# A causal attention and mixture layer on 8 cores: block 0 moves to another core, and the first loads are asked for ahead of the branch by place

## What was changed

Block 0 leaves the list of place 0 (30 blocks left, still K and V of 31) and joins that of place 2 (11 blocks). What depended on a contiguous run now goes by a list. The layer norm of tiles 0 to 3, the load of constants, of four row tiles and of the first two blocks of Wk come ahead of the branch on each engine but TensorE; the first block of Wk no longer waits for row tile 1. The copies of the first 16 transposes move from VectorE to ScalarE. TensorE's program is as before: its branch comes first.

```diff
-EDGES = [0, 31, 46, 56, 64]
+OWN = [list(range(1, 31)), list(range(31, 46)), [0, *range(46, 56)], list(range(56, 64))]
...
-            us = [(k, q) for k in range(s) for q in range(nb)]
-            us += [(s + t, q) for t in range(nb) for q in range(t, nb)]
+            us = [(k, q) for k in range(b) for q in range(nb) if k <= blk[s + q]]
...
+        def sync_start(E):
+            E.dma_start(out=pls[:], in_=pl_i).then_inc(s_pl, 16)
             E.dma_start(out=ids[:], in_=id_i).then_inc(s_id, 16)
...
+        def gpsimd_start(E):
+            for t in range(4):
+                E.dma_start(out=xrow(t), in_=xb[t * 128:(t + 1) * 128, :]).then_inc(s_x[t], 16)
+            w_load(E, R0, 0, wk, s_w[0])
+            E.wait_ge(s_x[3], 16)
+            w_load(E, R0, 1, wk, s_w[1])
...
-            for t in range(4):
-                x_load(t)
-            E.wait_ge(s_x[1], 16)
-            w_load(R0, 0, wk, s_w[0])
-            E.wait_ge(s_x[3], 16)
-            w_load(R0, 1, wk, s_w[1])
...
+        def vector_start(E):
+            for b in range(2):
+                E.memset(vst(b).rearrange("p (n c) -> p n c", c=129)[:, :, 128:129], 1.0
+                         ).then_inc(s_ones, 1)
+            for t in range(4):
+                for q in range(4):
+                    ln_stats(E, t, q)
+                ln_aggr(E, t)
+                if t >= 1:
+                    ln_norm(E, t - 1)
+            ln_norm(E, 3)
...
-            for q in range(4):
-                ln_step(0, q)
-            for k in range(16):
-                set_step(k)
...
+        def scalar_start(E):
+            def tr_copy(k):
+                t, q = k // 4, k % 4
+                E.wait_ge(s_tr, k + 1)
+                E.activation(out=xnt(0).rearrange("p (d r) -> p d r", r=CH
+                                                  )[:, 4 * q: 4 * q + 4, t * 128:(t + 1) * 128],
+                             in_=trp(k % 2).rearrange("p (d r) -> p d r", r=128),
+                             func=AF.Identity).then_inc(s_tc, 1)
+
+            ln_rstd(E, 0)
+            for t in range(4):
+                if t < 3:
+                    ln_rstd(E, t + 1)
+                for q in range(4):
+                    tr_copy(4 * t + q)
...
         @block.gpsimd
         def _(E):
+            gpsimd_start(E)
             place = core_place(E)
```

More of the change, by code:

```diff
@@ L35, in mkcfg @@
     D, T, H = c["D"], c["T"], c["H"]
-    assert EDGES[-1] * 128 == T
+    assert sorted(sum(OWN, [])) == list(range(T // 128))
     c["DC"] = D // 128
-    c["NOMAX"] = max(b - a for a, b in zip(EDGES, EDGES[1:]))
+    c["NOMAX"] = max(len(blk) for blk in OWN)
     c["S"], c["R"] = 32, 16
@@ L49, with __init__ @@
 class Plan:
-    def __init__(self, cfg, a, b):
+    def __init__(self, cfg, blk):
         H = cfg["H"]
         JC, NVC = cfg["JC"], cfg["D"] // 512
-        self.a, self.b, self.n = a, b, b - a
+        b = blk[-1] + 1
+        self.blk, self.b, self.n = blk, b, len(blk)
         self.nkv = -(-b // 4)
@@ L94, in __init__ @@
         self.npg = len(self.groups)
-        self.og = [(s, min(4, b - s)) for s in range(a, b, 4)]
+        self.og = [(s, min(4, self.n - s)) for s in range(0, self.n, 4)]
         self.ng = len(self.og)
@@ L110, in __init__ @@
         self.nag = -(-self.n // 3)
-        edges = [a + self.n * x // self.nag for x in range(self.nag + 1)]
+        edges = [self.n * x // self.nag for x in range(self.nag + 1)]
         self.ag = [(s, t - s) for s, t in zip(edges, edges[1:])]
-        if a == 0:
+        if self.nag > 8:
             x = self.ag
@@ L128, in __init__ @@
                 for y, (k, q) in enumerate(part):
-                    if k == s + q:
+                    if k == blk[s + q]:
                         tri.append(128 * y)
@@ L150, in __init__ @@
         self.nkb = self.nkv * NVC
[L154 to L161, removed]
+        self.own = [[] for c in range(self.nkv)]
+        for i, k in enumerate(blk):
+            part = self.own[k // 4]
+            if part and i % 4 and part[-1][1] + part[-1][3] == k % 4:
+                G, lb, slot, m = part[-1]
+                part[-1] = (G, lb, slot, m + 1)
+            else:
+                part.append((i // 4, k % 4, i % 4, 1))
     def nown(self, c):
@@ L184, in build_nc @@
     NGMAX = -(-NOMAX // 4)
-    PLANS = [Plan(cfg, a, b) for a, b in zip(EDGES, EDGES[1:])]
+    PLANS = [Plan(cfg, blk) for blk in OWN]
     nc = bass.Bass("TRN2", target_bir_lowering=False)
@@ L409, in build_nc @@
             sem(n) for n in ("bn_stats", "bn_aggr", "ln", "rstd", "norm"))
-        s_tr, s_tc = sem("xt_pe"), sem("xt_dve")
+        s_tr, s_tc = sem("xt_pe"), sem("xt_copy")
         s_mm, s_aev, s_dev, s_ones = sem("mm"), sem("act_ev"), sem("dve_ev"), sem("v_ones")
@@ L425, in build_nc @@
         block = e(nc.Block())
-        def sync_program(E, P):
+        def sync_start(E):
+            E.dma_start(out=pls[:], in_=pl_i).then_inc(s_pl, 16)
             E.dma_start(out=ids[:], in_=id_i).then_inc(s_id, 16)
@@ L432, in sync_program @@
             E.dma_start(out=mks[:], in_=mk_i).then_inc(s_mk, 16)
+        def sync_program(E, P):
             def own_store(c):
@@ L544, in xr_load @@
             def xr_load(i):
-                E.dma_start(out=xout(i), in_=xb[(P.a + i) * 128:(P.a + i + 1) * 128, :]
+                E.dma_start(out=xout(i), in_=xb[P.blk[i] * 128:(P.blk[i] + 1) * 128, :]
                             ).then_inc(s_xr[i % NXR], 16)
@@ L567, in sync_program @@
                 E.dma_start(out=ac_scr.rearrange("p (i h r) -> p i h r", h=H, r=128
-                                                 )[:, s0 - P.a: s0 - P.a + nb, h, :],
+                                                 )[:, s0: s0 + nb, h, :],
                             in_=obt(s % 2)[:, 0: nb * 128].rearrange("p (i r) -> p i r", r=128)
@@ L590, in sync_program, with w_load @@
                 E.wait_ge(s_out[i], 16 * len(range(i, P.n, NXR)))
-        def gpsimd_program(E, P):
[L593 to L597, removed]
+        def w_load(E, r, cb, src, s):
+            E.dma_start(
+                out=wblk(r, cb).rearrange("p (dc n) -> p dc n", n=512),
+                in_=src[:, cb * 512:(cb + 1) * 512].rearrange("(dc p) n -> p dc n", p=128),
+            ).then_inc(s, 16)
+        def gpsimd_start(E):
[4 more added lines that the diff above has]
+            w_load(E, R0, 1, wk, s_w[1])
+        def gpsimd_program(E, P):
             def x_load(t):
@@ L616, in gpsimd_program @@
             E.wait_ge(s_w[1], 16)
-            w_load(R0, 2, wk, s_w[2])
+            w_load(E, R0, 2, wk, s_w[2])
             E.wait_ge(s_x[3], 32)
-            w_load(R0, 3, wk, s_w[3])
+            w_load(E, R0, 3, wk, s_w[3])
             E.wait_ge(s_w[2], 16)
@@ L622, in gpsimd_program @@
                         in_=wr_i.rearrange("(dc p) s -> p dc s", p=128)).then_inc(s_wrs, 16)
-            w_load(R1, 0, wv, s_wv[0])
+            w_load(E, R1, 0, wv, s_wv[0])
             E.wait_ge(s_w[3], 16)
-            w_load(R1, 1, wv, s_wv[1])
+            w_load(E, R1, 1, wv, s_wv[1])
             E.wait_ge(s_wv[0], 16)
-            w_load(R1, 2, wv, s_wv[2])
+            w_load(E, R1, 2, wv, s_wv[2])
             E.wait_ge(s_wv[1], 16)
-            w_load(R1, 3, wv, s_wv[3])
+            w_load(E, R1, 3, wv, s_wv[3])
             first = P.b + P.sub[P.nkv]
@@ L634, in gpsimd_program @@
                 E.wait_ge(s_mm, P.grp0["K", P.nkv - 1] + 4 * (cb + 1))
-                w_load(R0, cb, wq, s_w[cb])
+                w_load(E, R0, cb, wq, s_w[cb])
             for t in range(first, P.nt):
@@ L643, in gpsimd_program @@
                 E.wait_ge(s_mm, P.grp0["Q", P.nc - 1] + 4 * (cb + 1))
-                w_load(R0, cb, wo, s_w[cb])
+                w_load(E, R0, cb, wo, s_w[cb])
             E.wait_ge(s_mm, P.npg + P.ng * JC)
@@ L672, in router_scores @@
                 for G, lb, slot, m in P.own[c]:
-                    if P.og[G][0] + slot == P.a:
+                    if G == 0 and slot == 0:
                         E.wait_ge(s_wrs, 16)
@@ L676, in router_scores @@
                     for l in range(lb, lb + m):
-                        o = 4 * c + l - P.a
+                        o = P.og[G][0] + slot + l - lb
                         for dc in range(DC):
@@ L768, in scores @@
                 for col, k, b0, nb in P.tiles[G][i][1]:
-                    q0 = (P.ag[G][0] - P.a + b0) * 128
+                    q0 = (P.ag[G][0] + b0) * 128
                     mm = E.matmul(scp(n)[:, col: col + nb * 128],
@@ L793, in p_v @@
                                       vth(P, h % 2)[:, k * 129:(k + 1) * 129],
-                                      start=(k == 0 and q == 0), stop=(k == s0 + q),
+                                      start=(k == 0 and q == 0), stop=(k == P.blk[s0 + q]),
                                       skip_group_check=True)
@@ L837, in tensor_program, with ln_stats, ln_aggr, ln_norm @@
                     out_tr(P.ngrp - 1)
-        def vector_program(E, P):
```

(66 more changed lines are left out.)

## The computation

```python
xn = _layernorm(x)
q = (xn @ Wq + bq).reshape(b, h, t, dh)
k = (xn @ Wk + bk).reshape(b, t, h, dh).transpose(0, 2, 3, 1)
v = (xn @ Wv + bv).reshape(b, t, h, dh).transpose(0, 2, 1, 3)
weights = softmax(q @ k * scale + mask)         # mask: causal
attn = (weights @ v).transpose(0, 2, 1, 3).reshape(b, t, h * dh) @ Wo + bo

sc = xn @ Wr.T                                  # 32 slots
g = softmax(sc) * top2_mask(sc); g = g / (g.sum(-1) + 1e-08)
ffn = einsum("bts,btsr,srh->bth", g, xn @ U, V) # r = 16
return x + attn + ffn * (0.9 + 0.2 * (g @ sigmoid(attr @ Wa)))
```

## Where the time went without the edit

| what | us |
|---|---|
| median of 3 runs | 3093.41 (3090.91 to 3414.42) |
| the profiled execution, its own time | 3088.46 |
| span of its slowest core (core 4, place 0) | 3085.3 |
| place 1 (cores 1, 5), spans | 3037.4, 3043.3 |
| first row tiles asked for, core 4 | 3.48 |
| first K product begins, core 4 | 36.70 |
| third block of Wk waited for until, core 4 | 82.77 |
| one row tile to the next at the start (transposes), core 4 | 6.1 |
| attention's Exp on ScalarE, core 4 | 916.8 busy, 736 tiles of 1319 ns |
| span of that core by chain of waits | PE 86%, ACT 8%, DMA 3%, issue 2%, DVE 1% |

### Profiler output for the unedited kernel

How to read it: one execution, slowest core, us unless ns; L and a number is a source line. 1 busy time by engine, 2 the same in 40 slices (tenths; PEclk the granted TensorE clock), 3 DMA queues, 4 the chain that set the end, 5 groups by cost and what they waited for, 6 DMA issues and landing times.

```text
span 3085.3 us, 57944 instructions; the slowest of 8 cores (2982.4 to 3085.3 us)
## 1 busy us (share of the span) xinstructions
PE 2989.1 (97%) x23155; PEld 1788.8 (58%) x23155; DVE 874.4 (28%) x2073; ACT 1134.8 (37%) x1151; POOL 61.4 (2%) x85
## 2 busy tenths in 40 slices
PE   5999999999999999999999999999999999999997
PEld 2444444444544444454488888888888874444443
DVE  3114223223125333311122222222222223333332
ACT  1100110110201222221299999989999970000000
POOL 1100000000000000000000000000000000000000
PEclk9999999999999999999999999999999999999999
DMA  9943222222643423239421122111211143444342
GB/s 172 182 87 90 56 83 81 56 84 82 136 94 58 129 62 68 73 93 262 145 85 59 57 82 74 57 57 60 95 60 57 57 140 135 165 143 170 144 162 85
DMA packets 178435, 311.49 MB, mean 101 GB/s; under 512 B 74435, under 2 KB 150756, under 8 KB 166244
## 3 DMA queue, kind: packets, MB, share of 16 engines
q1 hardware_dynamic: 131540, 237.13, 22.1%
q0 software_dynamic: 46608, 70.39, 14.5%
HBM read 259.91 MB, written 117.96 MB: 122 GB/s over the span
## 4 chain that ended last, share of the span: by engine, by line
PE 86%; ACT 8%; DMA 3%; issue 2%; DVE 1%; ACTq 0%; DVEq 0%; POOL 0%; POOLq 0%
PE ps L708 27%; PE ps L700 14%; PE ps L831 14%; PE ps L770 11%; PE ps L792 10%; ACT mem L1151 8%; PE ps L752 4%; PE ps L827 3%; DMA mem<-wk 2%; PE ps L658 2%; PE ps L801 1%; DMA mem<-xb 1%; PE ps L679 0%; PE ps L747 0%; DVE mem L1035 0%
## 5 line engine op out<-in xcount | busy, mean ns | idle before, releaser
L1151 ACT ACTIVATE mem<-ps 128x1536 bf16<-128x1536 f32 (+3 forms) x736 | 916.8, 1319 | 88.0 <-PE ps L770 83.3
L708 PE MATMUL ps<-mem 128*128 128x512 bf16 (+1 forms) x4096 | 890.0, 375 | 7.9 <-DMA mem<-wk 7.1
L708 PEld LDWEIGHTS ps<-mem 128*128 128x128 bf16 x4096 | 396.1, 98 | 434.2 <-issue 18.0
L792 PE MATMUL ps<-mem 128*128 128x129 bf16 x7936 | 574.7, 220 | 14.3 <-DVE mem L1035 13.5
L770 PE MATMUL ps<-mem 128*128 128x256 bf16 (+2 forms) x4096 | 555.8, 269 | 22.2 <-ACT mem L1151 17.9
L792 PEld LDWEIGHTS ps<-mem 128*128 128x128 bf16 x7936 | 503.9, 97 | 59.8 <-issue 22.2
L831 PE MATMUL ps<-mem 128*128 128x512 bf16 x1984 | 448.4, 379 | 0.0
L700 PE MATMUL ps<-mem 128*128 128x512 bf16 x1984 | 438.7, 379 | 0.0
L770 PEld LDWEIGHTS ps<-mem 128*128 128x128 bf16 x4096 | 336.6, 98 | 109.8 <-issue 45.3
L831 PEld LDWEIGHTS ps<-mem 128*128 128x128 bf16 x1984 | 194.1, 98 | 234.1
L700 PEld LDWEIGHTS ps<-mem 128*128 128x128 bf16 x1984 | 191.7, 98 | 220.3
(11 more groups left out here) (63 smaller groups left out, 829.7 us busy)
## 6 DMA issues: line engine op xcount, KB each, us to landing
mem<-xb SPq DMA_DIRECT2D x31, 1024.0 KB, 7.0
out<-mem SPq DMA_DIRECT2D x31, 1024.0 KB, 4.8
mem<-v_scr SPq DMA_DIRECT2D x16, 999.8 KB, 8.0
mem<-xb POOLq DMA_DIRECT2D x31, 512.0 KB, 5.9
mem<-xq POOLq DMA_DIRECT2D x31, 512.0 KB, 5.5
mem<-kt_scr SPq DMA_DIRECT2D x16, 992.0 KB, 5.0
mem<-qu_scr SPq DMA_DIRECT2D x16, 992.0 KB, 10.1
v_scr<-mem SPq DMA_DIRECT2D x28, 516.0 KB, 3.7
```

The costliest lines, as they stand in the source:

```text
L708: mm = E.matmul(pf[n % 4][:, 0: sub * 128], wblk(R0, i // 4)[:, dc * 512 + (i % 4) * 128: dc * 512 + (i % 4 + 1) * 128], xnt(b)[:, dc * CH ...
L792: mm = E.matmul(o_acc(s, q), ptp(n)[:, c0: c0 + 128], vth(P, h % 2)[:, k * 129:(k + 1) * 129], start=(k == 0 and q == 0), stop=(k == s0 + ...
L1151: E.activation(out=ptp(n)[:, 0:w], in_=scp(n)[:, 0:w], func=AF.Exp, bias=-C_SHIFT, scale=SCALE).then_inc(s_ex, 1)
```

## On the chip

Change in run time: -0.79%.

The changed kernel took 3068.98 us against 3092.56 for the kernel before on the same chip: a ratio of 0.9921, 95% interval 0.9899 to 0.9944, so 0.8% faster. The profiled execution of the changed kernel took 3065.24 us.

What follows compares the result with a forecast made beforehand. TensorE was taken to bound nearly the whole of each place; with place 0 relieved, place 3 sets the end: 3074.9 less 10 net gives 3065, plus 8 above the slowest span gives 3073 us, 8 in 10 between 3061 and 3086.

Steps and rivals of the forecast that it cites:

- The block takes about 45 us from place 0: TensorE at place 0: Wo product 14.5, last Q chunk 14, other products and router some 11, exp tiles perhaps 5.
- Place 0 gains 3 us more from the start: Start of place 0: 3 us more, beside the block's 45, bringing place 0 to roughly 3037.
- Place 3 now sets the end and gets 10 us, all from the start: Place 3's span: nothing from the block, 10 us net from earlier loads, ending at 3065 and setting the end.
- It gets about 9.3 because the Wk waits follow the transfers' rate, plus 2 to 3 for loads moved earlier still, less a little for TensorE's late entry: Place 3's start: 9.3 between two places' third Wk block, plus 2 to 3, less a little for TensorE: 10 net.
- The kernel ends 8 us above its slowest span: End of the kernel: 8 us above its slowest span as before, so place 3's 3065 gives 3073.
- The way to the slower side: Entry at place 3: instruction loads queue behind transfers, TensorE and ScalarE late, 30 us lost, 3113; no separate chance given.

## Looking back

### Why the prediction was right, and where its reasons were not

The kernel became 0.8% faster, 3068.98 us against 3092.56; forecast was 3073, 0.7% faster, in a range of 3061 to 3086. The main cause: block 0 had to leave place 0, whose cores set the time at 3085 us, so that the end passes to place 3, which stood at 3074 to 3075; and place 3 in turn lost 10 to 12 us because its loads are asked for at 1.56 us and no longer at 16. With the block moved alone the kernel took 3075.4 and 3077.3 us, with place 3 unmoved at 3073.1 and 3075.8. With the loads' issue hoisted as well, and nothing else, it took 3067.35 us, with place 3 at 3064.1. That is all of the gain.

- *The block takes about 45 us from place 0.* The size was right, in part by luck. Moved alone it took place 0's cores from 3084.3 and 3085.3 to 3039.8 and 3043.5. The two largest terms were sized at 14.5 (Wo product) and 14 (last Q chunk) and came out at 14.4 and 13.6. But TensorE's busy time fell by 53 to 55 us, not 45, and a new wait of 13.5 to 15.6 us near 165 us took most of the rest back: with blocks 1 to 30 the store of a chunk's own rows is split in two (one store of 2048 KB landed in 15.6 us, its two parts in 50.4 and 25.0), and the K store behind them holds up ScalarE and so TensorE. The sum had neither. Place 2 was put at 3025 or less and came to 3020.8 and 3024.9.
- *Place 0 gains 3 us more from the start.* Near in size, and for another reason; it did not touch the kernel's time. With the new start alone place 0's cores stood at 3085.1 and 3085.4, not below where they had been: they had asked for their first rows at 3.5 us already, and core 0 waited for its third Wk block until 83.8 us, against 81.8 before. With the block moved as well the start was worth 2.4 and 9.6 us there, as the new wait near 160 us shrank to 5.6 and 4.9.
- *Place 3 now sets the end and gets 10 us, all from the start.* Right, with 3065 forecast and 3063.7 and 3063.2 measured; moving the block alone left it where it was.
- *It gets about 9.3 because the Wk waits follow the transfers' rate, plus 2 to 3 for loads moved earlier still, less a little for TensorE's late entry.* The size was right, and this split was not, so that the 10 came out partly by luck. The third Wk block landed 8.8 us earlier (by 81.95, against a wait until 90.71), but TensorE did not wait for it any more. What held place 3 was the engines' entry into their programs: TensorE at 28.6 us, ScalarE at 64.0, VectorE at 65.9. With place 3's program put first on every engine, its fifteenth K group (16 matmuls each) began at 100.7 us, not 106.3, and only then were Wk's transfers its limit; they landed earlier too. So the late entries took 5.6 us at that point, more than "a little". The waits also stand behind each other: with ScalarE alone let in early, its 6.1 us wait became one of 6.4 us for VectorE, and the group began at 106.0.
- *The kernel ends 8 us above its slowest span.* Mis-sized: it was 1.5 us above it in the profiled execution and 5.3 by the median, which accounts for 3 of the 4 us by which the forecast was high. The 8 set a median of several executions against the span of another, faster one; within one execution the kernel before ended 3.2 us above its slowest span (3088.46 against 3085.3).
- *The way to the slower side: instruction loads behind eight megabytes of rows and weights, place 3 losing 30 us.* The mechanism is there in the numbers, the price was not. Each skipped program cost VectorE 4.2 to 5.3 us before, and 6.9 to 7.7 with nothing changed at its branch but the transfers ahead of it. But the passage runs beside the transfers that the stage needs anyway: ScalarE and VectorE reached their programs 21 and 27.5 us after their last shared work, and of that about 5.6 us were left at the fifteenth K group. The Trainium skill (DMA: Bandwidth & Descriptors, section Queues, rings and completion order) says that a DMA engine takes turns between its queues packet by packet, which would explain an instruction load that is slowed and not stopped; no run here separates this from other causes.
- *Not foreseen: the norms ahead of the branch and the copies on ScalarE bring nothing.* They put the first K product at 43.3 us, against 52.3 without them. The wait for ScalarE and the granted clock that it lowered (a group of 16 matmuls took 5.13 us, against 3.62) gave 7.6 us of the 9 back, and the kernel with the loads alone ahead of the branch took 3067.35 us, against 3068.98.

### What to carry to other kernels

When one core sets the time and another stands 10 us behind it, price a change by what the second core will do: 42 to 45 us off the first were worth about 13 here, until the second was moved too. When blocks change owner, look at what was grouped by their old bounds: here a store split in two cost the relieved core up to 15.6 us, unseen because it no longer set the time. In this kernel work put ahead of the branch helped only as far as the transfers go that the next stage waits for; hoist their issue first, and look which engine is then the late one, since an engine kept busy ahead of the branch enters its program later. The order of programs behind a chain of comparisons is a cost that is paid at the front by the last and at the end by the first, so the critical core's program belongs where its cost can be hidden.

### What the runs showed of the hardware that was not expected

- The exit costs about as much as the entry: 11 us more at place 0 than at place 3, against 12.6 us that GpSimd was later at place 3 than at place 0. From its last matmul to its last instruction the core at place 0, with three programs behind its own, took 17.1 us, places 1 and 2 took 14.6 and 9.5 (two programs and one), and place 3, with none, 6.0. With the order reversed places 0 and 3 took 6.0 and 16.5. In the kernel before, places 0 and 3 ended their last matmul within 0.6 us of each other; the 10 us between their spans were exit alone. In those last stretches of the kernel before, the DMA queues of place 0 took 17 packets of instruction loads, and those of place 3 none. Which engine leaves last was not looked at.
- The passage of VectorE past a skipped program, 4.2 to 5.3 us when the DMA queues carried little else, came to 6.9 to 7.7 us with row and weight transfers under way. In the changed kernel, where it works ahead of the branch, it came to 9.2, and to 7.0 for ScalarE.
- A store of 2 MB that landed in 15.6 us took 50.4 us for one part of 1.5 MB and 25.0 for the other of 0.5 MB once it was split, beside the same kinds of transfers, and the next K store on SyncE's queue landed 41 us after its issue.
- A wait of 6.1 us of TensorE cost a further 1.5 us: the mean granted clock was 0.71 and 0.72 in the two stretches of 6 us around it, and 1.00 in the same stretches of the kernel that had no such wait.
